# Energies of an axial attention: two 64x64 matmuls in column tiles in place of one 128x128 product per pair

## Chip, cores and metric

One core of one Trainium2 chip runs the whole program; the other cores are idle. The metric is the device time of one execution in microseconds (us), lower is better. The kernel before takes 3136.03 us, the median of three runs (3126.35 to 3140.51).

## The reference, cut to what matters

The input x is (8, 512, 128, 128), float32: 8 images of 512 channels, 128 rows and 128 columns. Per image:

```
qkv      = einsum('bchw,oc->bohw', x, qkv_w) + qkv_b        # 192 channels: q, k, v of 64 each
energy_h = einsum('bqhw,bkhw->bwqk', q, k)                  # for each column w: 64 x 64, summed over h
out_h    = einsum('bwqk,bkhw->bqhw', softmax(energy_h), v)
energy_v = einsum('bqhw,bkhw->bhqk', q, k)                  # for each row h: 64 x 64, summed over w
out_v    = einsum('bhqk,bkhw->bqhw', softmax(energy_v), v)
out      = einsum('bchw,oc->bohw', gamma * (out_h + out_v), out_w) + out_b + x
```

So each row and each column of an image has one 64x64 energy matrix, a product over 128 positions, and a softmax over its last axis. All matmuls named here are float32, except the last projection, which runs as two float32r products.

## The kernel before, in words

Each engine has its own program, written by hand in order, and the engines meet only at semaphores. An image passes through three phases.

**Rows.** 16 steps of 8 rows (4 pairs). In a step TensorE makes q, k and v of the 8 rows (`qkv`, line 396: 128 positions on the partitions, 192 channels along the free axis; 4 contraction tiles per row). VectorE adds the bias of q and k (line 745) into `qk_t`, ScalarE copies v (line 597). Then TensorE makes the row energies (line 445). One matmul takes the q of two rows as its 128 stationary columns and the k of the same two rows as its 128 moving columns:

```
last = nc.tensor.matmul(e_ps[:, j * P:(j + 1) * P], qk_t[:, 0, j, :, :], qk_t[:, 1, j, :, :],
```

Its 128x128 result holds the two wanted 64x64 blocks on its diagonal, and two mixed blocks that nobody reads. Four such products fill one bank of PSUM of 512 columns. Between the two halves of them stand the transposes of v (line 451). VectorE then reads the diagonal blocks through `own(energies, a)`, once for the 64 upper partitions (a = 0) and once for the 64 lower ones (a = 1): two `tensor_reduce` with max (line 757), and two subtractions of that maximum (line 761). ScalarE takes the exponential of all 128x256 at once (line 613). In the next step TensorE transposes it (line 407, after the first pair's qkv), ScalarE copies it to a block diagonal `bd` (line 588), TensorE multiplies it with v (line 417), and VectorE scales it by the reciprocal sum into `S` (line 733).

**Channels.** The kept q and k in `QK` are transposed channel by channel (line 505), with copies back by VectorE (line 797) and ScalarE (line 630), so that columns can be treated as rows were.

**Columns.** 16 groups of 8 columns in 8 turns of two groups, k = 0 and k = 1. TensorE's order in a turn is `probs_t(i, 0)` (line 472, transposes of the probabilities), `energies(i + 1, 0)` (line 464, four pair products as above), a projection if there is one, `probs_t(i, 1)`, `apply_cols(i, 0)` (line 483: 16 matmuls of 64x64, on the upper and the lower half of the array in turn), `energies(i + 1, 1)`, a projection, `apply_cols(i, 1)`. VectorE's order per group is the two maxima (line 775), the two subtractions (line 779), `add_s` of an earlier group (line 792), the sums of the exponentials (line 785) and their reciprocals (line 787), and one `add_x2` if there is a projection. GpSimd scales the probabilities (line 324), and `probs_t` waits for it.

The output projections of image b - 1 (`project`, line 381; the sum with x and bias on VectorE, line 712) are laid between the work of image b: four beside each of three in four row steps, three in the channel phase, one ahead of the first turn, and two in each of the first six turns. The first image has none. After the last image 16 steps of projections remain, an end that loads, adds and stores. SyncE loads the residual x (line 212) and stores the output (line 219), ScalarE's queue loads x for qkv into two slots (line 563); each of these slots is loaded again as soon as its rows are used.

The semaphores that the change touches: `v_max` and `h_max` count the maxima (VectorE waits for its own), `v_sub` and `h_sub[k]` count the subtractions. They count two per group; TensorE waits for them before it writes the energy bank again (lines 440, 461, 500), ScalarE before the exponential (lines 611, 616).

Of the kernel before, what the change touches and what calls it, by code (L numbers as in the profile page):

```python
# [12 lines left out]
D = C // 8  # L13
# [16 lines left out]
GW = 8  # L30
# [8 lines left out]
def axial_attention(nc, x, wqkv_t, qkv_b, wo_t, out_b, gamma, out):  # L39
# [17 lines left out]
    with ExitStack() as ctx:  # L57
# [303 lines left out]
        def _(pe):  # L361
# [59 lines left out]
            def step(b, s, lag, beside):  # L421
# [18 lines left out]
                pe.wait_ge(v_sub, 2 * t + 1)  # L440
                pe.wait_ge(v_stored, t + 1)
                for n in range(2):
                    pe.wait_ge(qk_kept, t * PAIRS + PAIRS // 2 + n + 2)
                    for j in range(2 * n, 2 * n + 2):
                        last = nc.tensor.matmul(e_ps[:, j * P:(j + 1) * P], qk_t[:, 0, j, :, :], qk_t[:, 1, j, :, :],  # L445
                                                start=True, stop=True)
# [40 lines left out]
            def middle(b, second):  # L487
# [5 lines left out]
                for i in range(NCG // 4):  # L493
                    if i == NCG // 8:
                        pe.wait_ge(qk_stored, 2 * (b + 1) * STEPS + 1)
                    for q in range(4):
                        if i == 0 and q == 2:
                            pe.wait_ge(v_stored, (b + 1) * STEPS + 1)
                        if i == 0 and q == 3:
                            pe.wait_ge(v_sub, 2 * (b + 1) * STEPS + 1)  # L500
# [59 lines left out]
        def _(act):  # L560
# [30 lines left out]
            def step(b, s, lag, split, following):  # L591
# [19 lines left out]
                act.wait_ge(v_sub, 2 * t + 3)  # L611
# [3 lines left out]
            def exps(b, i, k):  # L615
                act.wait_ge(h_sub[k], 2 * (b * TURNS + i) + 3)
# [79 lines left out]
        def _(dve):  # L696
            bias2 = bias_qkv[:].rearrange("p (q d) -> p q d", q=2).unsqueeze(2).broadcast_to([P, 2, 2, D])

            halves = (slice(0, D), slice(D, P))

            def own(energies, a):

                return energies.rearrange("p (j d) -> p j d", d=P)[halves[a], :, halves[a]]
# [33 lines left out]
            def step(b, s, lag, beside, kept=None):  # L737
# [18 lines left out]
                for a in range(2):  # L756
                    nc.vector.tensor_reduce(mx[0][halves[a], :], own(e_ps, a), axis=AX.X, op=ALU.max).then_inc(v_max, 1)
                dve.wait_ge(v_exp, t + 1)
                for a in range(2):
                    dve.wait_ge(v_max, 2 * t + a + 2)  # L760
                    nc.vector.tensor_tensor(es[0][halves[a], :, :], own(e_ps, a), over(mx[0], D)[halves[a], :, :],  # L761
                                            ALU.subtract).then_inc(v_sub, 1)
# [8 lines left out]
            def shifted(b, i, k):  # L771
                n = b * GROUPS + i * 2 + k
                dve.wait_ge(eh_done, n + 2)
                for a in range(2):
                    nc.vector.tensor_reduce(mx[k][halves[a], :], own(e_bank[k], a), axis=AX.X,
                                            op=ALU.max).then_inc(h_max, 1)
                for a in range(2):
# [126 lines left out]
```

## Time and profile before

| | |
|---|---|
| runs | 3126.35, 3136.03, 3140.51 us |
| span of the profiled execution | 3143.0 us |
| TensorE matmuls | busy 2864.8 us, 91% |
| TensorE weight loads | 2640.5 us, 84% |
| VectorE | 1684.1 us, 54% |
| ScalarE | 803.4 us, 26% |
| GpSimd | 605.4 us, 19% |
| DMA | 808.63 MB, 257 GB/s on average |

The span runs from the first to the last instruction of the profiled execution. No own time of that execution is listed beside it; its span is 0.2% above the median of the three runs and 0.1% above the longest. The chain that ended last is 38% TensorE, 35% DMA, 16% issue and 5% VectorE. A busy TensorE is not a TensorE at its peak: a float32 matmul of two operands is recorded as two MATMULs, each with a weight load of its own, whose durations overlap. What one costs in a stream is read from the distance of the starts, not from its duration.

### The profile page before, as it was taken

The numbers are of one execution on the slowest core, as the hardware profiler recorded it, in microseconds if no ns is written. First come the engines' busy times: TensorE is split into PE (matmuls) and PEld (weight loads), VectorE is DVE, ScalarE is ACT, GpSimd is POOL, SyncE is SP. The second block draws the span as 40 slices with busy tenths as digits, with TensorE's granted clock in tenths as the row PEclk, the third lists the DMA queues.
The fourth block names the chain that finished last, engine by engine and source line by source line (L and its number), as shares of the span: only waits on it lengthen the run. The fifth ranks groups of instructions, "written<-read, shape, count | busy, mean of one in ns | idle before, by whom it ended". The sixth has DMA issues, their size and how long they took to land.

```text
span 3143.0 us, 61091 instructions
## 1 busy us (share of the span) xinstructions
PE 2864.8 (91%) x19968; PEld 2640.5 (84%) x19968; DVE 1684.1 (54%) x2948; ACT 803.4 (26%) x1793; POOL 605.4 (19%) x737
## 2 busy tenths in 40 slices
PE   8998999999999999999899999999989999999873
PEld 8997888888888888888888888898888888889742
DVE  2336444664446644476444754448444584445863
ACT  1223222332123312232222322224212232223310
POOL 0001222111222122221122212112111221222140
PEclk9999999999999999999999999999999999999986
DMA  5540888758887588875889768986689966887799
GB/s 183 160 147 1 264 298 306 262 176 285 290 301 247 178 294 301 292 254 186 274 297 301 246 196 296 308 304 225 207 274 310 311 212 209 299 307 262 244 395 390
DMA packets 284093, 808.63 MB, mean 257 GB/s; under 512 B 20992, under 2 KB 21632, under 8 KB 283904
## 3 DMA queue, kind: packets, MB, share of 16 engines
q1 hardware_dynamic: 148736, 537.66, 47.6%
q10 hardware_dynamic: 135168, 268.45, 28.4%
q8 instruction: 118, 1.93, 0.3%
q14 instruction: 71, 0.58, 0.1%
HBM read 537.59 MB, written 268.44 MB: 256 GB/s over the span
## 4 chain that ended last, share of the span: by engine, by line
PE 38%; DMA 35%; issue 16%; DVE 5%; POOL 2%; SPq 2%; ACT 1%; POOLq 0%; DVEq 0%; ACTq 0%
PE psum L396 22%; DMA out<-x 20%; DMA x<-x 13%; PE psum L381 6%; PE psum L483 2%; DVE x L712 2%; PE psum L417 2%; DMA out<-QK 1%; PE psum L505 1%; PE psum L445 1%; PE psum L407 1%; POOL pr L324 1%; PE psum L464 1%; POOL s_hl L300 1%; SPq L212 1%
## 5 line engine op out<-in xcount | busy, mean ns | idle before, releaser
L396 PE MATMUL psum<-wqkv,x 128*128 128x192 f32 x8192 | 1445.6, 332 | 88.8 <-DMA x<-x 70.3
L396 PEld LDWEIGHTS psum<-wqkv,x 128*128 128x128 f32 x8192 | 1369.2, 194 | 131.4 <-issue 111.3
L712 DVE SCALAR_TENSOR_TENSOR x<-psum,bias_o,x 128x1024 f32<-128x1024 f32 x472 | 605.4, 1284 | 331.6 <-DMA x<-x 197.3
L745 DVE TENSOR_TENSOR qk_t<-psum,bias_qkv 128x256 f32<-128x256 f32 x512 | 217.1, 424 | 795.7 <-PE psum L396 795.1
L381 PE MATMUL psum<-s_hl,wo_hi 128*128 (+1 forms) x1024 | 470.3, 459 | 90.8 <-DVE x L712 57.7
L597 ACT ACTIVATE v_t<-psum 128x128 f32<-128x128 f32 x512 | 141.9, 277 | 1364.6 <-DVE qk_t L745 1363.9
L381 PE MATMUL psum<-s_hl,wo_lo 128*128 (+1 forms) x1024 | 414.8, 405 | 0.0
L300 POOL TENSOR_TENSOR s_hl<-S_late,s_hl (+1 forms) x182 | 232.2, 1276 | 728.0 <-ACT s_hl L577 684.1
L381 PEld LDWEIGHTS psum<-s_hl,wo_hi 128*128 128x128 f32 x1024 | 200.6, 196 | 154.1 <-DVE x L712 76.0
L279 POOL COPY QK<-qk_t 128x512 f32 (+1 forms) x256 | 149.8, 616 | 914.9 <-DVE qk_t L745 914.9
L483 PE MATMUL psum<-V,pt 64*64 64x64 f32 x4096 | 250.5, 285 | 0.3
L483 PEld LDWEIGHTS psum<-V,pt 64*64 64x64 f32 x4096 | 222.2, 152 | 31.4 <-issue 29.6
L381 PEld LDWEIGHTS psum<-s_hl,wo_lo 128*128 128x128 f32 x1024 | 200.9, 196 | 24.2
L324 POOL TENSOR_TENSOR pr<-pr,rs 128x256 f32<-128x256 f32 x128 | 78.1, 613 | 518.9 <-DVE rs L787 518.9
L624 ACT ACTIVATE pt<-psum 64x512 f32<-64x512 f32 x256 | 150.0, 586 | 74.2 <-PE psum L472 71.1
L505 PE MATMUL psum<-ident,QK 128*128 128x128 f32 x1024 | 158.0, 311 | 8.4 <-DVE es L761 8.4
L505 PEld LDWEIGHTS psum<-ident,QK 128*128 128x128 f32 x1024 | 155.1, 257 | 10.6 <-DVE es L761 9.7
L445 PE MATMUL psum<-qk_t 128*128 128x128 f32 x1024 | 163.3, 283 | 0.0
L300 POOL TENSOR_TENSOR s_hl<-S,s_hl x74 | 94.1, 1272 | 328.1 <-ACT s_hl L577 311.4
L445 PEld LDWEIGHTS psum<-qk_t 128*128 128x128 f32 x1024 | 146.0, 194 | 12.0
L464 PE MATMUL psum<-QK 128*128 128x128 f32 x1024 | 145.4, 288 | 1.3 <-DVE QK L797 0.9
L464 PEld LDWEIGHTS psum<-QK 128*128 128x128 f32 x1024 | 128.3, 197 | 14.2 <-issue 12.9
(39 smaller groups left out, 2183.5 us busy)
## 6 DMA issues: line engine op xcount, KB each, us to landing
x<-x ACTq DMA_DIRECT2D x256, 1024.0 KB, 7.4
x<-x SPq DMA_DIRECT2D x472, 512.0 KB, 6.2
out<-x SPq DMA_DIRECT2D x472, 512.0 KB, 6.9
QK<-x SPq DMA_DIRECT2D x40, 512.0 KB, 5.5
out<-QK SPq DMA_DIRECT2D x40, 512.0 KB, 8.2
wqkv<-wqkv_t SPq DMA_DIRECT2D x1, 384.0 KB, 7.1
qk_t<-wo_t SPq DMA_DIRECT2D x2, 128.0 KB, 7.8
bias_qkv<-qkv_b SPq DMA_DIRECT2D x1, 64.0 KB, 7.0
```

Source lines behind the costliest of these rows:

```text
L279: nc.gpsimd.tensor_copy(QK[:, q, bass.ds(s * ROWS, ROWS), :], qk_t[:, q].rearrange("p j a d -> p (j a) d")).then_inc(qk_stored, 1)
L300: nc.gpsimd.tensor_tensor(parts[other, :], held[half, bass.ds(at * PAIRS, PAIRS), :] .rearrange("p j w -> p (j w)"), parts[half, :].bitcas ...
L381: last = nc.tensor.matmul(to[:, a, :], w[:, o * P:(o + 1) * P], s_hl[:, bass.ds(t & 1, 1), a, :], start=(k == 0), stop=(k == 1))
L396: last = nc.tensor.matmul(bank[p % 2][:, r * 3 * D:(r + 1) * 3 * D], x1[slot][:, k, at:at + W], wqkv[:, k, :], start=(k == 0), stop=(k == ...
L445: last = nc.tensor.matmul(e_ps[:, j * P:(j + 1) * P], qk_t[:, 0, j, :, :], qk_t[:, 1, j, :, :], start=True, stop=True)
L464: last = nc.tensor.matmul(e_bank[k][:, j * P:(j + 1) * P], QK[:, 0, cols, :], QK[:, 1, cols, :], start=True, stop=True)
L483: last = nc.tensor.matmul(oh_bank[k][half, w * D:(w + 1) * D], pt[k][half, w, :], V[half, :, (i * 2 + k) * GW + w], start=True, stop=True)
L505: last = nc.tensor.transpose(ch_bank[q][:, c * P:(c + 1) * P], QK[:, ch // D, :, ch % D], ident[:])
L597: nc.scalar.activation(v_t[:, 2 * p % PAIRS:2 * p % PAIRS + 2, 2 * p // PAIRS, :], bank[p % 2][:, 0:6 * D].rearrange("p (r d) -> p r d", r ...
L624: nc.scalar.activation(pt[k][a * D:(a + 1) * D, :, :], pt_bank[k][0:D, :].rearrange("p (w d) -> p w d", w=GW), ACT.Copy)\
L712: nc.vector.scalar_tensor_tensor(out=x_in, in0=ps.rearrange("p a n -> p (a n)"), scalar=bias_o[:, o:o + 1], in1=x_in, op0=ALU.add, op1=ALU ...
L745: nc.vector.tensor_tensor(qk_t[:, :, j:j + 2, 2 * p // PAIRS, :], bank[p % 2][:, 0:6 * D].rearrange("p (r q d) -> p q r d", r=2, q=3)[:, 0:2],
```

## The change

TensorE makes two matmuls for each pair, one for each row (or column): 128 positions on the partitions, 64 stationary and 64 moving columns. The one with a = 0 writes the partitions 0 to 63, the one with a = 1 the partitions 64 to 127 of the same 64 columns of the bank. The four pairs fill 256 columns, and these hold only what is wanted. VectorE makes one maximum and one subtraction over 128 partitions x 256 elements. The semaphores count one per group.

```diff
-                pe.wait_ge(v_sub, 2 * t + 1)
+                pe.wait_ge(v_sub, t + 1)
...
-                        last = nc.tensor.matmul(e_ps[:, j * P:(j + 1) * P], qk_t[:, 0, j, :, :], qk_t[:, 1, j, :, :],
-                                                start=True, stop=True)
+                        for a in range(2):
+                            last = nc.tensor.matmul(e_ps[a * D:(a + 1) * D, j * D:(j + 1) * D], qk_t[:, 0, j, a, :],
+                                                    qk_t[:, 1, j, a, :], start=True, stop=True)
...
-                pe.wait_ge(h_sub[k], 2 * (b * TURNS + i) + 1)
+                pe.wait_ge(h_sub[k], b * TURNS + i + 1)
                 for j in range(GPAIRS):
-                    cols = slice(g * GW + 2 * j, g * GW + 2 * j + 2)
-                    last = nc.tensor.matmul(e_bank[k][:, j * P:(j + 1) * P], QK[:, 0, cols, :], QK[:, 1, cols, :],
-                                            start=True, stop=True)
+                    for a in range(2):
+                        col = g * GW + 2 * j + a
+                        last = nc.tensor.matmul(e_bank[k][a * D:(a + 1) * D, j * D:(j + 1) * D], QK[:, 0, col, :],
+                                                QK[:, 1, col, :], start=True, stop=True)
...
-                act.wait_ge(v_sub, 2 * t + 3)
+                act.wait_ge(v_sub, t + 2)
...
+            def pairs(energies):
+                return energies[:, 0:GPAIRS * D].rearrange("p (j d) -> p j d", d=D)
...
-                for a in range(2):
-                    nc.vector.tensor_reduce(mx[k][halves[a], :], own(e_bank[k], a), axis=AX.X,
-                                            op=ALU.max).then_inc(h_max, 1)
-                for a in range(2):
-                    dve.wait_ge(h_max, 2 * n + a + 2)
-                    nc.vector.tensor_tensor(es[k][halves[a], :, :], own(e_bank[k], a), over(mx[k], D)[halves[a], :, :],
-                                            ALU.subtract).then_inc(h_sub[k], 1)
+                nc.vector.tensor_reduce(mx[k][:], pairs(e_bank[k]), axis=AX.X, op=ALU.max).then_inc(h_max, 1)
+                dve.wait_ge(h_max, n + 2)
+                nc.vector.tensor_tensor(es[k][:], pairs(e_bank[k]), over(mx[k], D), ALU.subtract)\
+                  .then_inc(h_sub[k], 1)
```

The same is done to the maxima and subtractions of the row phase, and to the counts of the other waits on `v_sub` and `h_sub`. Nothing else is changed: no order, no buffer, no transfer.

## Rows read from the trace of the kernel before

**Rows 1.** The page: busy time, share of the span, instructions.
```profile
PE 2864.8 (91%) x19968; PEld 2640.5 (84%) x19968; DVE 1684.1 (54%) x2948; ACT 803.4 (26%) x1793; POOL 605.4 (19%) x737
```

**Rows 2.** Stretches: columns of image 0, rows and columns of image 1, end; last PEclk, DMA share, GB/s.
```profile
247.00:313.00 66.00, 56.90 (x705) 50.23 (x705) 45.72 (x112) 24.77 (x48) 9.76 (x16) 0.92 0.01 1
313.00:586.00 273.00, 256.25 (x1583) 242.46 (x1584) 129.72 (x217) 59.25 (x148) 56.10 (x69) 1.00 0.86 289
...
612.00:690.00 78.00, 70.38 (x756) 59.48 (x755) 63.12 (x126) 27.29 (x52) 14.88 (x20) 0.93 0.61 197
...
2985.00:3143.00 158.00, 85.80 (x256) 53.47 (x256) 80.63 (x64) 19.30 (x31) 40.82 (x32) 0.78 1.01 393
```

**Rows 3.** Waits of TensorE: us in total, times, longest.
```profile
PE psum L396 <- DMA x<-x: 70.3, 51, 9.5
...
PE psum L472 <- POOL pr L324: 42.6, 22, 4.3
...
PE psum L407 <- ACT pr L613: 15.4, 17, 1.3
```

**Rows 4.** Timeline, TensorE, one turn of image 0: start, duration, [idle before].
```profile
269.09 0.63 PE L472 MATMUL psum<-ident,pr 128*64 128x128 f32 x4
...
269.55 1.06 PE L464 MATMUL psum<-QK 128*128 128x128 f32 x8
...
271.17 0.60 PE L472 MATMUL psum<-ident,pr 128*64 128x128 f32 x4 [0.56 <-POOL pr L324]
...
271.70 1.96 PE L483 MATMUL psum<-V,pt 64*64 64x64 f32 x32
...
273.59 1.16 PE L464 MATMUL psum<-QK 128*128 128x128 f32 x8
...
274.67 1.96 PE L483 MATMUL psum<-V,pt 64*64 64x64 f32 x32
...
276.56 0.63 PE L472 MATMUL psum<-ident,pr 128*64 128x128 f32 x4
```

**Rows 5.** Timeline, VectorE and GpSimd ahead of the wait at 271.17.
```profile
267.30 0.88 DVE L775 TENSOR_REDUCE mx<-psum 64x4 f32<-64x256 f32 x2 [1.09 <-PE psum L464]
268.21 0.88 DVE L779 TENSOR_TENSOR es<-psum,mx 64x256 f32<-64x256 f32 x2
...
269.12 0.69 DVE L792 TENSOR_TENSOR S<-psum,S 128x512 f32 x1
...
269.73 0.41 DVE L785 TENSOR_REDUCE sm<-pr 128x4 f32<-128x256 f32 x1
...
270.43 0.61 POOL L324 TENSOR_TENSOR pr<-pr,rs 128x256 f32<-128x256 f32 x1 [3.52 <-DVE rs L787]
```

**Rows 6.** Groups by form: maxima, and VectorE's bias addition out of PSUM.
```profile
L745 DVE TENSOR_TENSOR qk_t<-psum,bias_qkv 128x256 f32<-128x256 f32 x512 | 217.1, 424 | 795.7 <-PE psum L396 795.1
...
L775 DVE TENSOR_REDUCE mx<-psum 64x4 f32<-64x256 f32 x256 | 108.1, 422 | 50.4 <-PE psum L464 43.9
```

**Rows 7.** Timeline, TensorE, a row step: stationary 128x64 between 128x128.
```profile
384.02 0.60 PE L407 MATMUL psum<-ident,pr 128*64 128x128 f32 x4
...
384.46 2.77 PE L396 MATMUL psum<-wqkv,x 128*128 128x192 f32 x16
```

**Rows 8.** Timeline, TensorE, columns of image 1: its start and its end.
```profile
617.92 1.03 PE L472 MATMUL psum<-ident,pr 128*64 128x128 f32 x4 [3.38 <-POOL pr L324]
...
682.86 0.60 PE L472 MATMUL psum<-ident,pr 128*64 128x128 f32 x4 [1.42 <-POOL pr L324]
```

**Rows 9.** The granted clock (third number from the end) after that start.
```profile
617.90:622.50 4.60, 4.58 (x18) 3.91 (x19) 2.72 (x5) 1.18 (x2) 0.46 (x1) 0.50 0.54 169
...
638.00:674.00 36.00, 35.90 (x387) 30.14 (x386) 32.96 (x66) 13.59 (x26) 7.47 (x10) 1.00 0.73 233
```

**Rows 10.** Timeline, TensorE, two turns with projections apart.
```profile
647.50 1.06 PE L464 MATMUL psum<-QK 128*128 128x128 f32 x8
...
656.40 1.06 PE L464 MATMUL psum<-QK 128*128 128x128 f32 x8
```

More of the change, by code:

```diff
@@ L499, in middle @@
                         if i == 0 and q == 3:
-                            pe.wait_ge(v_sub, 2 * (b + 1) * STEPS + 1)
+                            pe.wait_ge(v_sub, (b + 1) * STEPS + 1)
                         pe.wait_ge((ch_kept_dve, ch_kept_act)[q % 2], b * (NCG // 2) + max(2 * i - 1 + q // 2, 0) + 1)
@@ L615, in exps @@
             def exps(b, i, k):
-                act.wait_ge(h_sub[k], 2 * (b * TURNS + i) + 3)
+                act.wait_ge(h_sub[k], b * TURNS + i + 2)
                 nc.scalar.activation(pr[k][:], es[k][:], ACT.Exp).then_inc(h_exp, 1)
@@ L697, in _ @@
             bias2 = bias_qkv[:].rearrange("p (q d) -> p q d", q=2).unsqueeze(2).broadcast_to([P, 2, 2, D])
-            halves = (slice(0, D), slice(D, P))
-            def own(energies, a):
-                return energies.rearrange("p (j d) -> p j d", d=P)[halves[a], :, halves[a]]
+            def pairs(energies):
+                return energies[:, 0:GPAIRS * D].rearrange("p (j d) -> p j d", d=D)
             def over(v, n):
@@ L755, in step @@
                 dve.wait_ge(ev_done, t + 2)
-                for a in range(2):
-                    nc.vector.tensor_reduce(mx[0][halves[a], :], own(e_ps, a), axis=AX.X, op=ALU.max).then_inc(v_max, 1)
+                nc.vector.tensor_reduce(mx[0][:], pairs(e_ps), axis=AX.X, op=ALU.max).then_inc(v_max, 1)
                 dve.wait_ge(v_exp, t + 1)
-                for a in range(2):
-                    dve.wait_ge(v_max, 2 * t + a + 2)
-                    nc.vector.tensor_tensor(es[0][halves[a], :, :], own(e_ps, a), over(mx[0], D)[halves[a], :, :],
-                                            ALU.subtract).then_inc(v_sub, 1)
+                dve.wait_ge(v_max, t + 2)
+                nc.vector.tensor_tensor(es[0][:], pairs(e_ps), over(mx[0], D), ALU.subtract).then_inc(v_sub, 1)
             def round_of_steps(b, r):
@@ L773, in shifted @@
                 dve.wait_ge(eh_done, n + 2)
-                for a in range(2):
-                    nc.vector.tensor_reduce(mx[k][halves[a], :], own(e_bank[k], a), axis=AX.X,
-                                            op=ALU.max).then_inc(h_max, 1)
-                for a in range(2):
-                    dve.wait_ge(h_max, 2 * n + a + 2)
-                    nc.vector.tensor_tensor(es[k][halves[a], :, :], own(e_bank[k], a), over(mx[k], D)[halves[a], :, :],
-                                            ALU.subtract).then_inc(h_sub[k], 1)
+                nc.vector.tensor_reduce(mx[k][:], pairs(e_bank[k]), axis=AX.X, op=ALU.max).then_inc(h_max, 1)
+                dve.wait_ge(h_max, n + 2)
+                nc.vector.tensor_tensor(es[k][:], pairs(e_bank[k]), over(mx[k], D), ALU.subtract)\
+                  .then_inc(h_sub[k], 1)
             def sums_cols(b, i, k):
```

## The prediction, made before the changed kernel ran

> **What bounds the kernel now.** The page comes first: TensorE's matmuls are busy for 91% of the span and VectorE for 54% [rows 1], so a gain on VectorE counts only where TensorE waits for it. The table of stretches comes second, since the share is a mean over phases [rows 2]. In the row phase of image 1 TensorE is busy 256 of 273 us at full clock, with DMA at 0.86; in the column phase 70 of 78 us at a granted clock of 0.93. The end, 158 us at a DMA share of 1.01 and 393 GB/s, is set by transfers and nothing of this change touches it. The list of TensorE's waits comes third [rows 3]: 42.6 us in 22 waits of the probability transposes (line 472) for GpSimd, 15.4 us in 17 waits of the row transposes (line 407) for the exponential, 70.3 us for x. The first two stand behind the instructions that the change shortens. Last the timeline, to see what a wait hangs on.
>
> In a turn of image 0 the second L472 starts at 271.17 after 0.56 us of idling [rows 4]. GpSimd's scaling ahead of it starts at 270.43; it waited for the reciprocal, that for the sums (269.73), these for `add_s` (269.12), that for the two subtractions (268.21 to 269.09), and these for the two maxima, which began at 267.30 as soon as the energies were there [rows 5]. So the chain from energies to probabilities is late by 0.56 us, and 1.8 us of it are the four instructions. In a turn with projections there is hardly such a wait: two energies lie 8.90 us apart [rows 10].
>
> **Part 1, VectorE.** The two maxima of a group take 0.88 us, one each 422 ns for 64 partitions x 256 elements [rows 5, 6]. The bias addition reads 128x256 out of PSUM and takes 424 ns [rows 6]. So the time goes by elements per partition, and one maximum over 128x256 should take 0.42 us; the same for the subtraction. That is 4 x 0.42 + gaps = 1.80 us before (267.30 to 269.12) and 0.90 after, 0.9 us less per group. There are 128 row steps and 128 column groups, so 230 us of VectorE's work go, most of it beside a busy TensorE, worth nothing.
>
> What it is worth on the path:
> - Turns of image 0: the 0.56 us wait appears in six of its turns. The chain comes 0.9 us sooner, so the wait goes whole and 0.3 us of slack remain; late next is TensorE itself. 6 x 0.56 = 3.4 us.
> - End of each column phase: the last L472 waits 1.42 us [rows 8] with one group's chain ahead. 0.9 us less, 8 times: 7.2 us.
> - Start of each column phase: nothing overlaps yet, both groups' maxima and subtractions stand in VectorE's queue one behind the other before the first sums, and L472 waits 3.38 us [rows 8]. Two times 0.9 = 1.8 us less, 8 times: 14.4 us. These three kinds make up the 22 waits (6 + 8 + 8).
> - Turns with projections: of the 8.90 us, the four transposes twice, the energies twice, the 32-record products twice and two projections take some 8.7 us of TensorE by their starts. Five such turns in seven images at 0.15 us: 5 us, between 0 and 9.
> - Row steps: the 17 waits for the exponential are 0.9 us each [rows 3], and the exponential comes 0.9 us sooner. They could all go, 15 us; but behind them the same phase has waits for x [rows 3] that may only grow by what was won. I take half, 7.5 us, between 0 and 15.
>
> **Part 2, the clock.** After the wait of 3.38 us at the start of the columns the granted clock was 0.50 for 4.6 us, that is 1.2 instead of 2.4 GHz; later in the phase it is 1.00 [rows 9]. Over the 78 us of the phase it is 0.93 [rows 2], which costs (1 - 0.93) x 78 = 5.5 us per image, 44 us in eight. TensorE's idle stretch before the start falls from 3.4 to about 1.6 us, so some of the falls should not happen. The others follow waits at the end of the phase that mostly stay. I take a quarter, 11 us, between 0 and 25.
>
> **Part 3, TensorE.** A group has 8 float32 matmuls instead of 4, recorded as 16 pairs of load and matmul instead of 8. Eight of 128x128 took 1.08 us ahead of L483 (273.59 to 274.67), of which 0.19 is the first load, seen after L483 [rows 4]; in a stream they lie 0.112 us apart, 0.90 for eight. For 64x64 the nearest row is L483: 32 records from 271.70 to 273.59, 0.059 us each [rows 4]. 16 of them are 0.95 us. So a group costs 0.05 us more, not less: half the columns per record, twice the records. 256 groups: 13 us more. Upper bound of this price, each load unhidden: 0.059 + 0.059 = 0.12 us per record, 1.9 us per group. Lower bound: the two column tiles run at once, 0.03 us per record, 0.48 us per group. I stay with L483, whose matmuls have the same 64 stationary and 64 moving columns and change tiles in the same rhythm.
>
> The shape of the stationary part changes from 128x128 to 128x64 in the middle of a row step, four more changes per step. L407 stands in such a place already: its four records begin at 384.02 and the next L396 at 384.46 [rows 7], 0.44 us for what is 4 x 0.108 in a stream. A change costs under 0.02 us there. The bound above is what 64*64 shows: L472 to L483 in 0.53 instead of 0.43 [rows 4], 0.1 us. Priced at zero in the columns (L472 and the new energies have the same shape) and at 0.02 in the rows, with the 13 us rounded up for it.
>
> A sentence of the Trainium skill speaks against this change (TensorEngine Tiling (Array Packing), Key Properties): a change of the tiling mode, not just of the tile, drains TensorE. The trace agrees only in part: 0.01 us around L407, 0.1 to 0.2 us around L483. At 0.1 us for each of four changes in 128 steps the sum would be 51 us higher.
>
> **Sum.** Savings 3.4 + 7.2 + 14.4 + 5 + 7.5 + 11 = 48.5 us, costs 13 us, net 35.5 us: 3143.0 becomes 3107.5. That profiled execution stands 7 us above the median of the runs, so 3136 becomes 3100. Semaphore counts, one in place of two, and the queues of SyncE, ScalarE and GpSimd cost nothing: no instruction of theirs is added or moved. No wait is added either; `ev_done` and `eh_done` still stand on the last matmul of a group, and VectorE's max waits for it as before. With everything saved and TensorE's price at zero the net would be 3.4 + 7.2 + 14.4 + 9 + 15 + 25 = 74 us, 3062. With only the first three and 0.1 us for each change in the rows, 25 - 13 - 51 = -39 us, 3175.
>
> **Rivals.**
> - Column tiles run at once. For it: two matmuls on disjoint columns of the array need nothing of each other. Against: L483 alternates between two quarters of the array and still takes 0.059 us per record [rows 4]. It would give 0.90 - 0.48 = 0.42 us per group, 108 us, of which the waits for x take back perhaps a third: 3136 - 48 - 75 = about 3010.
> - Loads of the new shape are not hidden, slower than before. Both column tiles use all 128 rows of the array, where L483's two quarters lie in different rows as well, and that may be why its loads are hidden. The price is up to 1.9 - 0.9 = 1.0 us per group in all 256 groups, 256 us less the 48 us: 3340. It decides from 48 / 256 = 0.19 us per group, a record at 0.068 instead of 0.059 us; at 0.09 us it is +140 - 48, 3225. Against it: in L464 and L472 all rows are used and the load of one is hidden behind the matmul before [rows 4]. By the Trainium skill (TensorE: Matmul & The Clock Gate, Part 3) a load overlaps with matmuls in flight only when the row group differs; by that the price would be the full one, but the eight records of L464 at 0.112 us apart, each with a 128-column load inside, say otherwise.
> - No gain that can be seen. The row phase has DMA at 0.86 [rows 2] and waits for x; the 0.9 us in the rows are swallowed, the clock falls as often as before, turns with projections don't move, and 25 us of phase starts and ends stand against 13 us or more on TensorE: 3125 to 3136. For it: 54% against 91% [rows 1]. Against: the 22 waits for GpSimd are nobody else's.
>
> **How the numbers follow.** Forecast 0.62, tiles at once 0.07, no visible gain 0.18, slower 0.13. Under 0.5% (15.7 us) a measurement can't tell a change of this kernel from none. Faster: nearly all of the forecast and the tiles at once, 0.67; the same 0.20; slower 0.13. The range reaches from the sum with everything saved and a little of the tiles at once, 3050, to just above the case without gain, 3150, which takes in a price of 0.1 us per group; the far ends of both tile cases are left out.
>
> **What would show it.** One group of L775 and of L779 with x128, 128x256, about 422 ns; VectorE's busy time down by some 215 us to about 1470. L464 and L445 with x2048 each, 64 columns, starts 0.059 us apart. The 0.56 us waits in image 0 gone, the turn there at 6.9 to 7.0 us instead of 7.48; L472's wait at the phase start 1.6 us, at its end 0.5. Waits of L407 for the exponential near zero. The clock of the column phases above 0.95 in the mean. The forecast falls if L464's records lie further apart than 0.068 us, if the step time in the row phase grows by more than 0.1 us, or if waits for x or for L712 grow by as much as was won.

## The result, and the profile after

The changed kernel takes 3054.99 us, the median of four runs (3039.94 to 3060.34), against 3131.19 us for the kernel before on four runs. The ratio is 0.976, 95% interval 0.973 to 0.979: faster by 76 us where 36 were forecast. A second measurement of the same kernel (the last experiment) gave 0.978, 0.974 to 0.981. The prediction named the direction; the size was half of what came.

The profiled execution took 3051.16 us with a span of 3049.2, so 2 us lie around the span. Its page, the line of busy times, answers to [rows 1]:

```profile
PE 2825.6 (93%) x22016; PEld 2532.2 (83%) x22016; DVE 1455.1 (48%) x2436; ACT 799.0 (26%) x1793; POOL 605.4 (20%) x737
```

2048 matmul records more, 512 VectorE instructions less, 229 us of VectorE's work gone. TensorE's busy time fell by 39 us although it has more to issue: a first sign that the new matmuls are not dearer. The stretches of image 0's columns, image 1's rows and columns, and the end answer to [rows 2] (length, busy of TensorE, its loads, VectorE, ScalarE and GpSimd, then granted clock, DMA share, GB/s):

```profile
247.80:302.90 55.10, 50.42 (x832) 42.90 (x832) 30.85 (x79) 24.76 (x48) 9.76 (x16) 0.97 0.01 2
302.90:578.00 275.10, 261.55 (x1717) 239.63 (x1716) 117.10 (x187) 58.42 (x148) 56.40 (x69) 0.99 0.85 289
601.80:670.50 68.70, 63.03 (x884) 51.32 (x884) 48.59 (x94) 27.74 (x52) 14.85 (x20) 0.98 0.69 225
...
2892.00:3049.00 157.00, 86.61 (x256) 53.60 (x256) 80.78 (x64) 17.65 (x28) 38.39 (x30) 0.77 1.00 390
```

The columns of image 0 fell from 66 to 55 us, those of image 1 from 78 to 69. Its rows took 273 before and 275 now, the end 158 and 157. Most of the time came out of the column phases. The waits of TensorE answer to [rows 3]:

```profile
PE psum L396 <- DMA x<-x: 70.9, 48, 9.5
...
PE psum L474 <- POOL pr L324: 18.0, 16, 2.7
...
PE psum L485 <- ACT pt L626: 5.6, 21, 0.4
...
PE psum L507 <- DVE es L758: 1.2, 4, 0.4
```

One wait of the kernel before belongs beside them. It stands in front of the channel phase's transposes (line 505, now 507), for the subtraction of the last row step, and the prediction has no term for it:

```profile
PE psum L505 <- DVE es L761: 8.4, 6, 1.8
```

The probability transposes (now line 474) wait 18.0 instead of 42.6 us, the six waits inside image 0's turns are gone, and a small new one stands in their place: the 64x64 products (line 485) wait 0.2 to 0.4 us for ScalarE's copy. The wait of the row transposes for the exponential, 15.4 us before, is down to 0.4 us. The waits for x are what they were. The turn of image 0 answers to [rows 4]:

```profile
265.15 0.63 PE L474 MATMUL psum<-ident,pr 128*64 128x128 f32 x4
265.71 0.69 PE L466 MATMUL psum<-QK 128*64 128x64 f32 x16
266.33 0.63 PE L474 MATMUL psum<-ident,pr 128*64 128x128 f32 x4
267.15 1.96 PE L485 MATMUL psum<-V,pt 64*64 64x64 f32 x32 [0.20 <-ACT pt L626]
269.04 0.69 PE L466 MATMUL psum<-QK 128*64 128x64 f32 x16
269.65 1.96 PE L485 MATMUL psum<-V,pt 64*64 64x64 f32 x32
271.54 0.63 PE L474 MATMUL psum<-ident,pr 128*64 128x128 f32 x4
```

Two things are to be seen. The turn takes 6.39 us instead of 7.47 (265.15 to 271.54), twice the 0.56 us of the wait. And the sixteen records of the energies take 0.62 us (265.71 to 266.33), where eight took 1.08 and where the prediction had 0.95: 0.038 us per record. Three groups of VectorE and the new form of the energies, by form, answer to [rows 6]:

```profile
L466 PE MATMUL psum<-QK 128*64 128x64 f32 x2048 | 87.3, 230 | 1.2 <-DVE QK L790 0.9
...
L772 DVE TENSOR_TENSOR es<-psum,mx 128x256 f32<-128x256 f32 x128 | 54.3, 424 | 4.4
L770 DVE TENSOR_REDUCE mx<-psum 128x4 f32<-128x256 f32 x128 | 54.2, 424 | 107.3 <-PE psum L466 107.3
L755 DVE TENSOR_REDUCE mx<-psum 128x4 f32<-128x256 f32 x128 | 53.5, 418 | 31.6 <-PE psum L446 31.6
```

VectorE's instructions take 424 ns for 128 partitions as they did for 64.

Read off the starts in the timelines, the column phase of a later image falls into pieces that answer to [rows 8, 10]:

| piece, image 1 (us) | before | after |
|---|---|---|
| first energies to first probability transposes | 6.35 | 4.21 |
| first turn, with projections | 11.10 | 8.25 |
| five turns with projections, each | 8.98 | 8.26 |
| turn without projections | 6.90 | 6.39 |
| last turn, first to second transposes | 2.05 | 1.07 |
| from there to the next image's qkv | 6.9 | 7.5 |

### The profile page after: what moved, and what is told of

Same layout as the page of the kernel before. It is cut to its first block, busy times and chain, and to the rows that moved or that the text cites. A ratio compares the mean times of both kernels' runs of the same rounds, so it can differ in the third digit from the quotient of the medians.

```text
span 3049.2 us, 64111 instructions
## 1 busy us (share of the span) xinstructions
PE 2825.6 (93%) x22016; PEld 2532.2 (83%) x22016; DVE 1455.1 (48%) x2436; ACT 799.0 (26%) x1793; POOL 605.4 (20%) x737
## 4 chain that ended last, share of the span: by engine, by line
PE 55%; DMA 31%; issue 6%; DVE 4%; SPq 1%; ACT 1%; POOL 1%; POOLq 0%; ACTq 0%; DVEq 0%
PE psum L396 26%; DMA out<-x 16%; DMA x<-x 13%; PE psum L381 10%; PE psum L485 8%; DVE x L711 2%; PE psum L466 2%; PE psum L474 2%; PE psum L417 2%; PE psum L507 1%; DMA out<-QK 1%; PE psum L446 1%; PE psum L407 1%; PE psum L452 1%; POOL s_hl L300 1%
## 5 line engine op out<-in xcount | busy, mean ns | idle before, releaser
L396 PE MATMUL psum<-wqkv,x 128*128 128x192 f32 x8192 | 1449.0, 332 | 90.3 <-DMA x<-x 70.9
L610 ACT ACTIVATE V<-psum,bias_v 128x512 f32 (+1 forms) x128 | 88.1, 688 | 184.1 <-PE psum L452 184.1
L417 PE MATMUL psum<-V,bd 128*128 (+1 forms) x1024 | 135.0, 275 | 0.0
L446 PEld LDWEIGHTS psum<-qk_t 128*64 128x64 f32 x2048 | 80.4, 136 | 62.1 <-DVE qk_t L744 37.4
L417 PEld LDWEIGHTS psum<-V,bd 128*128 128x128 f32 x1024 | 130.8, 192 | 0.0
```

Source lines behind the costliest of these rows:

```text
L396: last = nc.tensor.matmul(bank[p % 2][:, r * 3 * D:(r + 1) * 3 * D], x1[slot][:, k, at:at + W], wqkv[:, k, :], start=(k == 0), stop=(k == ...
L417: last = nc.tensor.matmul(ov_ps[:, j * W:(j + 1) * W], bd[:, j, :], V[:, bass.ds(s * PAIRS + j, 1), :], start=True, stop=True)
L446: last = nc.tensor.matmul(e_ps[a * D:(a + 1) * D, j * D:(j + 1) * D], qk_t[:, 0, j, a, :], qk_t[:, 1, j, a, :], start=True, stop=True)
```

## Experiments

Four numbers per kernel stand in the next table beside the time: the column phases of images 0 to 6 added up, one middle turn of image 0, the mean of the five middle turns with projections, and the row phases of images 1 to 7 added up, all from one profile each. The ratio is to the kernel before, with its 95% interval.

| kernel | us | ratio | columns | turn, image 0 | turn with proj. | rows |
|---|---|---|---|---|---|---|
| before | 3131 | 1 | 532.9 | 7.47 | 8.98 | 1957 |
| the change | 3055 | 0.976 (0.973-0.979) | 471.7 | 6.39 | 8.26 | 1938 |
| TensorE's part alone | 3099 | 0.989 (0.986-0.993) | 515.4 | 7.01 | 8.70 | 1932 |
| VectorE's part alone | 3075 | 0.983 (0.979-0.987) | 486.7 | 6.86 | 8.63 | 1949 |
| change in the columns only | 3060 | 0.979 (0.974-0.984) | 468.7 | 6.39 | 8.26 | 1940 |
| change in the rows only | 3118 | 0.998 (0.994-1.001) | 526.5 | 7.48 | 8.98 | 1942 |

### TensorE's part alone

```diff
 def own(energies, a):
-    return energies.rearrange("p (j d) -> p j d", d=P)[halves[a], :, halves[a]]
+    return energies[:, 0:GPAIRS * D].rearrange("p (j d) -> p j d", d=D)[halves[a], :, :]
```

The matmuls stay as changed; there are two maxima, two subtractions and their counts as before.

> TensorE's half of the change alone: energies in column tiles, packed in 256 columns, but VectorE still makes two maxima and two subtractions per group, each on 64 partitions. Theory A (the two column tiles overlap: 16 records take 0.61 us in the columns instead of 0.9 to 1.08, and each change of shape in the rows costs some 0.05 to 0.1 us, +0.17 us per step): turns with projections fall from 8.98 to about 8.6 us, where VectorE's own 8.54 us hold them; the rows lose 128 x 0.17 = 22 us; in sum 3115 to 3140 against 3131. Theory B (the gain of the change is all VectorE's, the tiles only cost, as predicted at +13 us): 3145 or more. The waits of the transposes for GpSimd and of the row transposes for the exponential stay in both.

3099.0 us, ratio 0.989, 29 to 33 us faster, more than either theory gave. Image 0's turn is 0.46 us shorter. Theory A expected the rows to take back 22 us; they did not get longer (1932 us). The turns with projections stop at 8.6 and 8.8 us; what stops them is VectorE, as theory A had it (timeline, TensorE):

```profile
649.64 0.69 PE L466 MATMUL psum<-QK 128*64 128x64 f32 x16
650.59 0.50 PE L381 MATMUL psum<-s_hl,wo_hi 128*128 128x512 f32 x1 [0.26 <-DVE x L714]
...
658.26 0.69 PE L466 MATMUL psum<-QK 128*64 128x64 f32 x16
659.42 0.50 PE L381 MATMUL psum<-s_hl,wo_hi 128*128 128x512 f32 x1 [0.47 <-DVE x L714]
```

Behind the shorter energies the projection waits for VectorE's sum of the projection before.

### VectorE's part alone

```diff
 def pairs(energies):
-    return energies[:, 0:GPAIRS * D].rearrange("p (j d) -> p j d", d=D)
+    return energies.rearrange("p (j d) -> p j d", d=P)[:, :, 0:D]
```

One maximum and one subtraction as changed, the matmuls 128x128 as before.

> VectorE's half alone: the pair products of 128x128 as in the kernel before, but one maximum and one subtraction per group over 128 partitions x 256 elements. They read the first 64 columns of each pair on all partitions, so odd rows and columns get the mixed block instead of their own energies; the time does not depend on that. Theory A: phase starts and ends 22 us, image 0 3 us, waits for the exponential up to 15 us, some clock: 3085 to 3100 against 3131; the turns with projections stop at TensorE's own 8.7 us. Theory B: as the whole change, 3055. If the two halves only pay together in the turns, e1's and e2's gains add up to less than the 76 us of the change.

3074.5 us, ratio 0.983, 54 us less, and 10 us below the low end of theory A (3085). A turn with projections (timeline, TensorE) shows where:

```profile
626.16 0.63 PE L472 MATMUL psum<-ident,pr 128*64 128x128 f32 x4
626.63 1.06 PE L464 MATMUL psum<-QK 128*128 128x128 f32 x8
627.44 0.48 PE L381 MATMUL psum<-s_hl,wo_hi 128*128 128x512 f32 x1
...
634.78 0.63 PE L472 MATMUL psum<-ident,pr 128*64 128x128 f32 x4
```

8.62 us with no idle at all: this is TensorE's own time for the turn with the old matmuls. The prediction had put it at 8.7 or more, since in the kernel before the projection begins 1.01 us after the energies; here it begins 0.81 us after them. 0.2 us of that distance was a wait for VectorE. The matmul's row in the trace of before doesn't show it; the row of the projection's weight load does (timeline, kernel before, weight loads, the turn that begins at 656.40):

```profile
657.48 0.19 PEld L381 LDWEIGHTS psum<-s_hl,wo_hi 128*128 128x128 f32 x1 [0.21 <-DVE x L712]
```

The energies' share of such a turn is then the difference to the change, 8.62 to 8.26.

The two halves take 17 and 46 us off the seven column phases, the whole change 61: nearly their sum. The thought that they pay only together is wrong, except for a little in the turns with projections: there the halves give 0.28 and 0.35 us, the whole 0.72.

### The change in the columns only, and in the rows only

Each is the changed kernel with the other side undone. Columns only, where the rows' side is as before:

```diff
-                        for a in range(2):
-                            last = nc.tensor.matmul(e_ps[a * D:(a + 1) * D, j * D:(j + 1) * D], qk_t[:, 0, j, a, :],
-                                                    qk_t[:, 1, j, a, :], start=True, stop=True)
+                        last = nc.tensor.matmul(e_ps[:, j * P:(j + 1) * P], qk_t[:, 0, j, :, :], qk_t[:, 1, j, :, :],
+                                                start=True, stop=True)
...
-                nc.vector.tensor_reduce(mx[0][:], pairs(e_ps), axis=AX.X, op=ALU.max).then_inc(v_max, 1)
+                for a in range(2):
+                    nc.vector.tensor_reduce(mx[0][halves[a], :], own(e_ps, a), axis=AX.X, op=ALU.max).then_inc(v_max, 1)
```

Rows only: the same for e_bank[k], h_max and h_sub[k].

> The whole change in the column phase, the row phase as before (pair products, two maxima and two subtractions). If column tiles cost in the rows, since each step changes the shape four times (+0.17 us per step by the trace, 22 us) and the 0.9 us of VectorE bring at most the 15 us of waits for the exponential: 3040 to 3055, as fast as the whole change or faster. If the rows gained by the change: 3065 to 3080.

> The whole change in the row phase, the column phase as before. Theory A (transfers of x hold the rows: TensorE's 0.17 us more per step and the 15 us of waits for the exponential that go are both taken up by the waits for x): the same as the kernel before within 0.3%, 3115 to 3135 against 3125. If the rows gain what the profiles of before and after differ by in them, 18 us: 3107. If TensorE's added 22 us are on the path: 3140.

The columns alone give 0.979 (3060 us, between the two outcomes that had been written down), the rows alone 0.998 with an interval that reaches from 0.994 to 1.001. So most of the gain is the columns'; the rows' side gives something between 18 us and nothing. In the row phases the profiles can't narrow it: with the rows as before, they add up to 1957, 1940 and, in the experiment below with a filled idle stretch, 1948 us; with the changed rows to 1931 to 1950. The 19 us that the profiles of before and after differ by there are within that scatter, and are not put down to the change. In the channel phases behind the rows it does show. Over images 1 to 7 they add up to 169 to 175 us in the four kernels whose row maxima and subtractions are as before, and to 163 to 167 in the ten that have one of each: some 8 us, most of it the wait for the subtraction shown with the result (8.4 us before, 8.5 with the change in the columns only, 1.2 with it in the rows only).

### The order of the two tiles

```diff
-                for j in range(GPAIRS):
-                    for a in range(2):
+                for a in range(2):
+                    for j in range(GPAIRS):
```

In the rows the same within each half of the step.

> The changed kernel with the same matmuls in another order: first all of the upper column tile (a = 0), then all of the lower one. If the speed comes from neighbours in different column tiles running at once, records are 0.059 us or more apart again within a tile: 16 records 0.9 instead of 0.61 us, column phases longer by 5 us each, rows by up to 0.25 us a step, 3090 to 3120. If it comes from the smaller size alone, nothing changes: 3055.

And with both rows of a pair in one column tile (the lower partitions get no energies):

```diff
-                        last = nc.tensor.matmul(e_bank[k][a * D:(a + 1) * D, j * D:(j + 1) * D], QK[:, 0, col, :],
+                        last = nc.tensor.matmul(e_bank[k][0:D, (2 * j + a) * D:(2 * j + a + 1) * D], QK[:, 0, col, :],
```

> The changed kernel, but in the column phase all eight energies of a group go to the upper column tile (partitions 0 to 63, 512 columns of the bank); VectorE reads as before, so the lower partitions get no energies. The time does not depend on it. Theory A (neighbours overlap only in different column tiles): 16 records take 0.9 us as in the grouped order, 0.056 each, column phase 72.5 us. Rival (a change of output columns or bank address is enough, or small matmuls are just fast): 0.61 us, 68.7.

Timeline, TensorE, image 0, grouped order:

```profile
267.46 0.97 PE L466 MATMUL psum<-QK 128*64 128x64 f32 x16
268.36 0.63 PE L474 MATMUL psum<-ident,pr 128*64 128x128 f32 x4
```

The same with one tile only:

```profile
266.82 1.15 PE L466 MATMUL psum<-QK 128*64 128x64 f32 x16
267.89 0.63 PE L474 MATMUL psum<-ident,pr 128*64 128x128 f32 x4
```

0.90 and 1.07 us for the sixteen records that take 0.62 in alternating tiles: 0.056, 0.067 and 0.038 us each. The instructions are alike in size and number, so it is the alternation that makes them fast. A narrow window at the start of each group shows how. In the first 0.08 us two records have begun in alternating tiles (the changed kernel), one in a single tile:

```profile
265.71 0.28 PE L466 MATMUL psum<-QK 128*64 128x64 f32 x2
266.82 0.27 PE L466 MATMUL psum<-QK 128*64 128x64 f32 x1
```

By the starts of the single records, they come in pairs 0.006 us apart in alternating tiles, with 0.058 us from pair to pair; in a single tile they come one by one, 0.058 us apart. So inside a group a record costs 0.029 us; the mean of 0.038 has the group's first and last step in it. In the grouped order the second tile's records begin when the first tile still has three to start, and 3 x 0.058 is the 0.17 us that it saves against one tile.

The grouped kernel takes 3067.3 us (ratio 0.981, 0.977 to 0.984), less than the 3090 to 3120 expected: its turn with projections takes 8.83 us and its seven column phases 492.9 us instead of 471.7, more than VectorE's part alone, but the whole is only 12 us above the change, and the two intervals overlap. The single-tile kernel took 3105.7 us in one run. By the Trainium skill (TensorEngine Tiling (Array Packing), Key Properties) different tiles can execute loads and matmuls in parallel; these three distances agree. In the rows, with four records per tile in the grouped order, hardly anything changed (0.39 us for eight records instead of 0.38).

### The moving operand of the 64x64 products

The nearest row had been L483 at 0.059 us, and it alternates between two quarters too. In the kernel before, its records already begin in pairs, as a window of 0.11 us at the start of the group shows:

```profile
271.70 0.31 PE L483 MATMUL psum<-V,pt 64*64 64x64 f32 x2
```

The pairs are 0.007 us wide and 0.110 us apart. The two quarters did run at once; each record was slow. Its moving operand is one column of v, elements 512 bytes apart.

```diff
-                                                V[half, :, (i * 2 + k) * GW + w], start=True, stop=True)
+                                                V[half, (i * 2 + k) * 4 + w // 2, w % 2 * D:(w % 2 + 1) * D], start=True, stop=True)
```

> The changed kernel, but the 64x64 products of the column phase read 64 neighbouring columns of v instead of a column of v with a step of 512 bytes (so they multiply with the wrong part of v). They alternate between two quarters of the array and still take 0.059 us per record, against 0.038 for the energies in alternating column tiles. If the strided moving operand is why, 32 records take 1.2 us instead of 1.89 and a column phase some 10 us less. If it is the quarters (different rows and columns), 1.89 us stays.

2983.8 us in one run, some 70 us below the change. The timeline of TensorE in image 0:

```profile
265.21 1.15 PE L485 MATMUL psum<-V,pt 64*64 64x64 f32 x32
266.29 0.69 PE L466 MATMUL psum<-QK 128*64 128x64 f32 x16
```

32 records in 1.08 us, 0.034 each, instead of 1.89; the pairs are now 0.058 us apart, as those of the energies. So the row that the price was taken from was slow for a reason that the energies don't share. The Trainium skill has an SBUF rule that bears on it (SBUF — State Buffer, Door 1: The DMA port swizzle): accesses that leave a 16-byte line for a new one pay a penalty, so fp32 elements can be strided for free only within four. The direction agrees; the size here is 0.025 us per record of 64 columns.

### Shapes changed in the row step

```diff
-                for n in range(2):
+                v_transposes(0)
...
+                for j in range(PAIRS):
+                    for a in range(2):
...
+                last = v_transposes(1)
```

All 16 energies of a step stand between the two pairs of transposes.

> The changed kernel with another order in the row step: transposes of the first half of v, then all energies of the step, then the other transposes; two changes of shape per step instead of four. Theory A (each change of shape costs TensorE 0.05 to 0.1 us): qkv, energies and transposes of a step take about 1.25 us instead of 1.51 from the start of the first to the next qkv, 128 x 0.26 = 33 us of TensorE's work less; if the rows follow TensorE, 3025 to 3040 against 3055 of the changed kernel; if transfers hold the rows, waits for x grow by what TensorE wins and it stays at 3050 to 3060. Rival (the distance after a change of shape is only how starts are recorded): 1.5 us as before in the new order too, 3055.

First the changed kernel, a step without waits:

```profile
400.78 0.40 PE L381 MATMUL psum<-s_hl,wo_lo 128*128 x1
401.11 0.45 PE L446 MATMUL psum<-qk_t 128*64 128x64 f32 x8
401.49 0.44 PE L452 MATMUL psum<-ident,v_t 128*128 128x128 f32 x2
401.86 0.45 PE L446 MATMUL psum<-qk_t 128*64 128x64 f32 x8
402.24 0.44 PE L452 MATMUL psum<-ident,v_t 128*128 128x128 f32 x2
402.52 2.77 PE L396 MATMUL psum<-wqkv,x 128*128 128x192 f32 x16
```

Then the new order:

```profile
330.30 0.39 PE L381 MATMUL psum<-s_hl,wo_lo 128*128 128x512 f32 x1
330.53 0.38 PE L445 MATMUL psum<-ident,v_t 128*128 128x128 f32 x2
330.84 0.69 PE L452 MATMUL psum<-qk_t 128*64 128x64 f32 x16
331.46 0.44 PE L445 MATMUL psum<-ident,v_t 128*128 128x128 f32 x2
331.74 2.77 PE L396 MATMUL psum<-wqkv,x 128*128 128x192 f32 x16
```

And the kernel before, first and last of the same stretch:

```profile
1319.33 0.40 PE L381 MATMUL psum<-s_hl,wo_lo 128*128 x1
...
1320.90 1.30 PE L396 MATMUL psum<-wqkv,x 128*128 128x192 f32 x7
```

From the last projection matmul to the next qkv: 1.57 us before, 1.74 with the change, 1.44 in the new order. The starts of the single records say why. Inside the groups, the 16 new records of a step need 0.46 us, where the eight of before need 0.90. But from the transposes to the energies the start comes after 0.20 us instead of 0.11, and the second pair after 0.11 instead of 0.06: 0.14 us for the change. On the way back it is 0.16 us. Four changes less the 0.44 us saved make the 0.17 us more, and two changes less make the 0.30 us less of the new order. The profile puts idle time of the weight loads ahead of the energies down to VectorE's qk_t (37.4 us in 126 waits), but qk_t was written at least 0.21 us before each of these loads began, and where TensorE does wait for it, in the new order, it starts 0.06 us behind it. And yet the kernel takes 3057.1 us (ratio 0.977, 0.975 to 0.980), no different from the change. In steps without a projection TensorE now waits for VectorE, 13 us in all, and the waits for x are 80.2 instead of 70.9 us. Together that is 22 of the 38 us won; the row phases did not get shorter. Neither 0.17 us more of TensorE's work per step nor 0.30 less shows in the time.

### The clock

```diff
+                    if i == 0:
+                        for _ in range(12):
+                            nc.tensor.transpose(pt_bank[0][0:D, 0:P], ident[:, 0:D], ident[:])
                     probs_t(b, i, 0)
```

In the kernel before it is 28 of them.

> The changed kernel with 12 additional transposes of the identity, results unused, laid into TensorE's idle 1.7 us at the start of each column phase. If the falls of the granted clock at the start of the column phases come from that idle stretch, they go: in the profile of the changed kernel three of seven later images lose 3.4 us of half clock there, 1.7 us each, so at most 5 to 10 us off 3055. If only the long idle at the image's end counts, no difference, 3055; 0 to 3 us more where the additional work is in the way.

> The kernel before with 28 additional transposes of the identity (about 3 us) in TensorE's idle 3.4 us at the start of each column phase; nothing else. In its profile seven of eight starts are followed by 3.4 to 6.8 us at half clock, 34 us, which cost 17 us. If the clock falls because of that idle stretch, this kernel takes 3110 to 3120 against 3130, and the forecast's 11 us for the clock is of the right size; if not, 3130.

In the changed kernel the falls at the phase start went. The same stretch of image 4, first the changed kernel, whose idle ended at 1716:

```profile
1717.00:1721.00 4.00, 4.00 (x40) 3.14 (x38) 2.55 (x5) 2.70 (x6) 0.62 (x1) 0.66 0.89 303
1711.80:1782.00 70.20, 64.53 (x884) 52.32 (x884) 48.60 (x94) 27.84 (x52) 14.85 (x20) 0.97 0.68 219
```

Then image 4's columns with the 12 transposes laid in, which begin at 1703.5:

```profile
1703.50:1772.00 68.50, 64.32 (x896) 52.61 (x896) 48.56 (x94) 27.72 (x52) 14.87 (x20) 1.00 0.70 225
```

The granted clock is 1.00 instead of 0.97 and the phase 68.5 instead of 70.2 us. All later images now show a first turn of 8.25 us, where the changed kernel has 8.25, 9.4 or 9.7. In the columns that is 4 us in sum; in the second profile of the changed kernel, taken for the last experiment, six of the seven first turns are long, 9 us in sum. The kernel takes 3039.7 us (ratio 0.972, 0.970 to 0.973), 15 us below the change's median and more than the 5 to 10 us expected. Its interval overlaps that of the change's first measurement and lies below that of the second (0.974 to 0.981). So the filling gains, but the profiles tie only 4 to 9 us of it to these falls; the rest stays open.

In the kernel before the same filling brought nothing that can be measured: 3122.1 us, ratio 0.9997 (0.997 to 1.002). Its wait for GpSimd fell from 42.6 to 18.1 us and the clock at the phase start stayed at 1.00, the first turn fell from between 9.2 and 11.1 to 9.22 us. But the column phase of a later image shrank by only some 0.6 us, as the stretch from its last transposes to the next image grew from 7.1 to 7.9 us: TensorE idles longer before the next qkv, 3.49 instead of 2.89 us in image 3. With image 0 the seven column phases are 5 us shorter. The forecast's 11 us for the clock did not come by keeping the clock up there.

### A version that goes further

```diff
-                nc.scalar.activation(V[:, bass.ds(s * PAIRS, PAIRS), :],
-                                     vt_ps[:].rearrange("p (j w) -> p j w", j=PAIRS),
+                nc.scalar.activation(v_rows[:], vt_ps[:].rearrange("p (j w) -> p j w", j=PAIRS),
...
+                nc.scalar.activation(V[:, :, bass.ds(s * PAIRS, PAIRS)], v_rows[:].rearrange("p j w -> p w j"),
+                                     ACT.Copy).then_inc(v_cols, 1)
```

> The changed kernel with the 12 additional transposes at the start of the column phase and v kept by columns: ScalarE stores each step's v in a small buffer for the row products, and after the exponential copies it a second time into V with the rows innermost, so that the 64x64 products of the columns read neighbouring elements. The output is complete. If the strided operand is what made those products slow: 1.08 instead of 1.89 us for 32 records, 1.5 us per turn, column phases of 60 instead of 68.7 us, near 3040 - 70 = 2970. ScalarE has 0.7 us more in each of 128 steps, beside TensorE. If the strided write is much slower than 0.7 us on ScalarE (over some 3 us), it delays the copies of v in the next step and the gain shrinks.

It joins the column tiles, the filled stretch, and a v that is kept by columns; the second added line stands behind the exponential. 2991.4 us, ratio 0.959 (0.955 to 0.962), 64 us below the change and 48 below the filled kernel, where 70 had been expected: the column phases give 64 (466.8 to 403.2), but the row phases are 18 us longer in its profile (1931 to 1950, both within the scatter above). The second copy costs ScalarE more than the 0.7 us expected, but under the 3 us that would have hurt (by form; then the product's timeline):

```profile
L623 ACT ACTIVATE V<-v_rows 128x512 f32<-128x512 f32 x58 | 63.6, 1096 | 0.0
```

```profile
263.85 1.15 PE L487 MATMUL psum<-V,pt 64*64 64x64 f32 x32
264.93 0.69 PE L468 MATMUL psum<-QK 128*64 128x64 f32 x16
```

A column phase takes about 59.8 us. Its turns with projections take 6.8 to 7.0 us, and TensorE waits for VectorE's projection sums again (55.7 us in 64 waits): the two engines are close to each other once more.

### The change measured again

> The changed kernel once more, beside the one above on the same chip, for a direct comparison and a narrower ratio: 0.976 of the kernel before. If the column phase carries the whole gain, this one's lead over the kernel with the change in the rows alone is the whole 70 to 76 us.

3057.7 us, ratio 0.978 (0.974 to 0.981), on the chip that ran the rows-only kernel at 3118.0 and the kernel before at 3128.9. The lead over rows-only is 60 us, not the 70 to 76 that it would be if the columns carried everything; the other 11 us agree with the 8 us of the channel phases, though the rows-only interval also allows nothing.

## Why the prediction was half right

- **VectorE's instructions, 0.9 us less per group:** right. 424 ns for 128x256, busy time 229 us less.
- **Image 0's turns, 0.56 us less:** right for VectorE's part, which alone brings 7.47 to 6.86 us; the rest, to 6.39, is the energies.
- **Start of the columns, 1.8 us:** 2.14 us, right within a fifth; VectorE's part alone brings 2.02.
- **End of the columns, 0.9 us:** the wait fell from 1.42 to 0.45 us, and the last turn's two groups of transposes lie 0.98 us closer, but 0.39 us of waiting for ScalarE came behind them and the stretch to the next image grew from 7.1 to 7.5 us. This term was worth 0.6 us per image.
- **Turns with projections, 0.15 us:** mis-sized. 0.72 us, five times in seven images, 25 us instead of 5. Half (8.98 to 8.63) is VectorE's: the 8.90 us were one turn, and the five have a mean of 8.98; and TensorE's own time had been added up from the starts of matmuls in the trace of before, between which waits of the weight loads for VectorE lay. The other half is TensorE's.
- **Waits for the exponential, 7.5 us:** they went, 15.4 to 0.4 us, but the rows-only kernel gains between nothing and 18 us, so what they were worth is not settled.
- **Channel phases, no term:** 8 us, the wait of their transposes for the subtraction of the last row step. The list of waits in the kernel before had it.
- **Clock, 11 us:** too high for its reason. Filling the idle stretch in the kernel before shortened seven column phases by 5 us and brought nothing measurable in the whole. With the change, the first turn with projections keeps its clock in four of seven images in one profile, in one of seven in the other.
- **The price of the energies, 13 us more:** the step that failed. 0.62 us per group in the columns instead of the 0.95 assumed, so it is a gain. With VectorE's part as it is, it is worth 15 us in the seven column phases (486.7 to 471.7), with VectorE's part undone 17, instead of costing 6. The bounds had held it (0.48 to 1.9 us); what was wrong was the row that it was taken from. L483 has the same number of columns and the same alternation, but a strided operand, and the prediction didn't ask what else set its 0.059 us. It even took that figure as evidence against tiles that run at once, while the single records of the same row begin two at a time. The rival in which the tiles run at once had a chance of 0.07; by the grouped and the single-tile order its mechanism is right, and inside a group its 0.03 us per record is too. What it left out are the changes at a group's edges: a group takes 0.62 us in the columns instead of its 0.48, and a row step gets longer.
- **Shape changes, 0.02 us per step in the rows and none in the columns:** too low in both. Four changes cost 0.60 us in a row step, and in the columns too the first energies begin 0.20 us after the last transpose (265.51 to 265.71) instead of 0.11. The price came from L407, which is recorded as 128*64 like the energies but follows and precedes 128*128 matmuls without a gap; the recorded shape alone does not tell a dear change from a free one. What does is not shown. In the rows it made no difference to the time.
- The rival of hidden loads, the slower side, is out: at 0.038 us per record nothing is exposed.

In sum, in the seven column phases whose ends are marked by the next image, the forecast had some 31 us less and 61 came. By place, 20 of the missing 30 lie in the turns with projections, 4 in the turns without them, 4 in image 0; the starts and first turns gave 4 more than forecast, the ends 2 less. By cause, about 21 are the energies, which were to cost 6 and gave 15, and about 10 are VectorE's part, which gave 46 where the terms add up to 36. Outside these phases the channel phases were 9 us shorter in the profiles and the last column phase with the end 5, which makes 75 of the 76 us. The two profiled executions lie 94 us apart, not 76; the other 19 are the rows, within their scatter.

## What to carry to other kernels

Price a new matmul from a row only after asking what sets that row: its operand's stride, its tile and its neighbours. Count the starts of its single records before using its mean as evidence that two tiles do not run at once. Small matmuls paid here when neighbours stood in different column tiles, 0.62 us a group against 0.90 grouped and 1.07 in one tile, so write them alternating. And where two engines have nearly the same time per turn, add up TensorE's own time from a stretch in which neither its matmuls nor its weight loads wait, or the waits between its starts are taken for work.

## What the runs showed of the hardware that was not expected

- 16 float32 records of 128x64 stationary and 64 moving columns: 0.038 us each in alternating column tiles, 0.056 in grouped ones, 0.067 in a single tile. Inside an alternating group they begin in pairs, 0.058 us from pair to pair.
- 32 records of 64x64 in two alternating quarters: 0.059 us each with a moving operand of 512-byte steps, 0.034 with neighbouring elements.
- A change from 128*128 transposes into the energies' column tiles costs 0.14 us in a row step, the way back 0.16; a step with four changes is 0.30 us longer than one with two. The 128*64 transposes of line 407 stand between 128*128 matmuls at no cost (four in 0.44 us).
- Filling TensorE's idle stretch at the start of the column phase kept the granted clock at 1.00 there in both kernels, and made the seven column phases 5 us shorter in each. The whole time fell by 15 us in one and not measurably in the other.
- ScalarE copying 128x512 elements, read in steps of 512 bytes and written as four neighbours every 256 bytes, took 1.10 us; out of PSUM in order 0.69.
